# Down products of the experts issued in pairs of chunks, in a two-layer AdaLN transformer kernel on eight cores

**Profiler page.** How to read it: one execution, slowest core, us unless ns; L and a number is a source line. 1 busy time by engine, 2 the same in 40 slices (tenths; PEclk the granted TensorE clock), 3 DMA queues, 4 the chain that set the end, 5 groups by cost and what they waited for, 6 DMA issues and landing times.

```text
span 225.6 us, 4302 instructions; the slowest of 8 cores (223.8 to 225.6 us)
## 1 busy us (share of the span) xinstructions
PE 193.6 (86%) x1633; PEld 151.1 (67%) x1633; DVE 148.1 (66%) x445; ACT 107.6 (48%) x237; POOL 69.4 (31%) x92
## 2 busy tenths in 40 slices
PE   7899786799959999999999999999956968977373
PEld 5795554466535689999999999999942454434241
DVE  0225899857988578765465745764477697874752
ACT  2004455379345654334322433456794498951410
POOL 7144299904856202411400100000026214451110
PEclk9755699589997999999999999999995599979655
DMA  6999111011640301000000000000000000000001
GB/s 134 288 317 331 61 48 46 1 49 50 147 133 0 96 0 49 1 0 3 0 3 0 0 3 1 1 3 0 3 0 0 0 3 0 3 1 3 1 0 47
DMA packets 4853, 10.31 MB, mean 46 GB/s; under 512 B 608, under 2 KB 2016, under 8 KB 4704
## 3 DMA queue, kind: packets, MB, share of 16 engines
q1 hardware_dynamic: 4832, 10.03, 15.2%
HBM read 9.77 MB, written 0.26 MB: 44 GB/s over the span
## 4 chain that ended last, share of the span: by engine, by line
PE 59%; DVE 21%; DMA 6%; ACT 5%; issue 3%; SPq 3%; POOL 1%; DVEq 0%; ACTq 0%
PE bank L917 13%; PE bank L895 7%; PE bank L896 6%; PE bank L897 6%; DMA ratio<-in_gu 6%; DVE negmax L1199 5%; PE bank L796 3%; DVE q_t L1144 3%; PE bank L749 3%; DVE probs L1352 2%; PE bank L672 2%; PE bank L692 2%; PE bank L753 2%; PE bank L747 1%; PE bank L799 1%
## 5 line engine op out<-in xcount | busy, mean ns | idle before, releaser
L895 PE MATMUL bank<-tt_hi,gu_hi 128*128 128x256 f32 x128 | 41.1, 321 | 1.0 <-DVE hidden L1306 0.9
L623 ACT ACTIVATE silu_g<-bank 128x256 f32<-128x256 f32 x64 | 24.1, 388 | 37.4 <-PE bank L897 34.9
L1306 DVE TENSOR_TENSOR hidden<-silu_g,bank 128x256 f32<-128x256 f32 x64 | 26.0, 413 | 17.6 <-ACT silu_g L623 17.3
L917 PE MATMUL bank<-w_down,hidden 128*128 128x128 f32 x256 | 36.4, 275 | 0.1
L896 PE MATMUL bank<-tt_lo,gu_hi 128*128 128x256 f32 x128 | 35.8, 280 | 0.0
L897 PE MATMUL bank<-tt_hi,gu_lo 128*128 128x256 f32 x128 | 35.8, 280 | 0.0
L917 PEld LDWEIGHTS bank<-w_down,hidden 128*128 128x128 f32 x256 | 32.8, 191 | 0.8 <-issue 0.3
L438 POOL TENSOR_SCALAR_AFFINE_SELECT probs<-probs 128x256 f32<-128x256 f32 (+1 forms) x24 | 13.5, 573 | 56.7 <-DVE probs L1352 56.5
L489 POOL TENSOR_TENSOR gu_lo<-ratio,gu_hi 128x512 fp32r<-128x512 f32 x16 | 20.2, 1274 | 25.5 <-ACT gu_hi L630 25.5
L895 PEld LDWEIGHTS bank<-tt_hi,gu_hi 128*128 128x128 f32 x128 | 24.2, 189 | 2.4 <-DVE hidden L1306 1.9
L896 PEld LDWEIGHTS bank<-tt_lo,gu_hi 128*128 128x128 f32 x128 | 24.2, 189 | 0.1
(11 more groups left out here) (212 smaller groups left out, 394.0 us busy)
## 6 DMA issues: line engine op xcount, KB each, us to landing
ratio<-in_gu SPq DMA_DIRECT2D x16, 256.0 KB, 2.8
w_down<-in_L_ffn_down_proj SPq DMA_DIRECT2D x1, 2048.0 KB, 16.9
probs<-in_wd SPq DMA_DIRECT2D x3, 512.0 KB, 6.3
ratio<-in_wmod_b SPq DMA_DIRECT2D x1, 640.0 KB, 11.8
late<-in_late SPq DMA_DIRECT2D x1, 622.0 KB, 10.1
x_in<-in_L_attn_x SPq DMA_DIRECT2D x2, 128.0 KB, 6.9
out<-x_a SPq DMA_DIRECT2D x2, 128.0 KB, 1.9
ratio<-in_wmod_a SPq DMA_DIRECT2D x1, 128.0 KB, 5.5
```

What stands on the lines that cost most here:

```text
L623: act.activation(silu_g[:, c % 2, :], GU[i][c % len(GU[i])][:, 0:T], ACT.Silu).then_inc(silu_done.of(i), 1)
L895: pe.matmul(dst, gu_hi[:, n, c, :], tt_hi[i][:, :], start=True, stop=False, skip_group_check=True)
L917: last = pe.matmul(BOUT[:, t * P:(t + 1) * P], hidden[:, (i * NCH + c) % HIDDEN, t * P:(t + 1) * P], w_down[:, c, :], start=k == 0 and t = ...
L1306: dve.tensor_tensor(hidden[:, (i * NCH + c) % HIDDEN, :], silu_g[:, c % 2, :], GU[i][c % len(GU[i])][:, T:2 * T], ALU.mult).then_inc(hidde ...
```

**Starting point.**

| what | value |
|---|---|
| median of 3 runs | 229.15 us (227.71 to 229.28) |
| the profiled execution's own time | 227.36 us |
| its span (cores 223.8 to 225.6) | 225.6 us |
| TensorE matmul busy | 193.6 us, 86% |
| VectorE busy | 148.1 us, 66% |
| ScalarE busy | 107.6 us, 48% |
| GpSimd busy | 69.4 us, 31% |
| TensorE on the chain that ended last | 59% |
| gate and up products | about 80 to 164 us of the span |
| TensorE busy in 80 to 160 us, four windows of 20 us | 19.68, 19.57, 19.71, 20.00 us |
| granted clock in these windows | 1.00 |

**Task.**

```python
x = L0_attn_x                                    # 16 x 256 x 128
h = _layernorm(x) * (1 + ca) + sa                # adaLN columns of layer 0
x = x + ga * _L0_attn_ref(h, ...)                # 16 heads of 8, causal softmax
h = _layernorm(x) * (1 + cb) + sb
x = x + gb * _L0_ffn_ref(h, ...)
...                                              # layer 1: rational attention, low-rank experts

def _L0_ffn_ref(x, ...):                         # the part that the change touches
    h = x + _layer_norm(x, ln1_g, ln1_b) @ attn_w.T
    t = _layer_norm(h, ln2_g, ln2_b).reshape(-1, H)
    top_vals, top_idx = jax.lax.top_k(t @ gate_w.T, 2)
    ...                                          # comb: softmax of the two, 0 elsewhere
    for e in range(8):
        g = t @ gate_proj[e].T                   # 128 -> 512
        u = t @ up_proj[e].T
        oe = (silu(g) * u) @ down_proj[e].T      # 512 -> 128
        out = out + comb[:, e:e + 1] * oe
    return h + out
```

**Patch.** The TensorE stream issues the down products of two chunks one behind the other, after every second chunk of gate and up products, where it issued one chunk's after most chunks; the condition that held the first chunk of an expert back falls away. On VectorE the accumulation of a finished expert stands one chunk later in the stream, behind the `hidden` product that it preceded. The order strings and the number of steps are unchanged.

```diff
@@ pe_k
                     last.then_inc(gu_done.of(i), 1)
-                    while down + LAG[i] + (down % CH == 0) <= i * NCH + c:
-                        yield
-                        pe_down(pe, *divmod(down, NCH))
-                        down += 1
+                    while down + 1 + LAG[i] <= i * NCH + c:
+                        for _ in range(2):
+                            yield
+                            pe_down(pe, *divmod(down, NCH))
+                            down += 1
@@ dve_k
-                    if c % CH == LAG[i] - 1 and c >= CH:
+                    if c % CH == LAG[i] and c >= CH:
                         yield
                         dve_expert(dve, i, c // CH - 1)
-                    if c == LAG[i] - 1 and i:
+                    if c == LAG[i] and i:
                         yield
                         dve_expert(dve, i - 1, NE - 1)
                         yield from dve_mixed(dve, i - 1)
```

**Predicted.** TensorE was taken to bound the kernel, nearly always busy. Pairs counted 0.0 to 0.2 us, entry 0's waits 3.6 to 4.2 us less about a fifth, entry 1 nothing; 3.0 us was kept, giving 226.2 us, range 224.0 to 229.0.

**Effect.** Slower: a run takes 0.94% more time than it did.

The changed kernel took 230.40 us (median of 15 runs, 229.34 to 231.75), beside 228.73 us for the kernel before on the same chips: ratio 1.0094, 95% interval 1.007 to 1.0117. It is slower by 0.9%, where 226.2 us was predicted, with a range up to 229.0 us. The profiled execution of the changed kernel took 230.78 us with a span of 229.1 us (cores 224.9 to 229.1).

The account below looks back on a forecast made before the run.

Parts of the forecast that it names:

- The named saving is small: On TensorE, issuing down products in pairs, with fewer changes between fp32 and fp32r, saves only 0.0 to 0.2 us.
- In entry 0 the accumulation stands ahead of a hidden product and TensorE waits behind both; this wait of 0.6 us an expert will go: Batch entry 0, chunk 7: wait goes in six or seven experts, 3.6 to 4.2 us, about a fifth already filled; 3.0 kept.
- Entry 1 has four banks and shows no such wait, so nothing is won there, and all behind it starts earlier: Expert stage of batch entry 1: no wait on chunks, so no gain there; everything behind simply starts earlier.
- The way to slower that was named: Later accumulation makes downs or entry 0's second layer wait, 0.3 us in all 16 experts: about 231.5 us; chance of slower 0.07.

**Why the prediction was wrong.**

**The cause.** VectorE's accumulation of an expert was moved one chunk later in both batch entries. At one place in entry 1, expert 3, this put it behind two copies of the second layer (1.38 us) and a hidden product that waits for ScalarE; TensorE's next down product needs the accumulated bank, and TensorE sat idle for 1.96 us at 146 to 148 us. With this one accumulation alone put back the changed kernel took 226.71 us, ratio 0.9928 to before, where the whole change took 230.40 us, ratio 1.0094. With it alone late in the kernel that has the change in entry 0 only, the time was 229.97 us (ratio 1.006) instead of 225.78 us (ratio 0.9895).

**The account.** The stage from the first to the last gate product took 83.4 us before. With the accumulations of entry 1 left in their old place it was 81.2 us: 2.2 us won in entry 0. With all late but that of expert 3, 81.7 to 81.8 us: 0.6 us lost by the others, all of it behind 150 us, in the last experts of entry 1. With all late on the one core that kept its clock, 83.9 us: 2.1 us for expert 3. On most cores whose clock fell, 85.3 to 85.4 us: another 1.5 us. Together -2.2 + 0.6 + 2.1 + 1.5 = 2.0 us. These terms are differences of one length from kernel to kernel, so they must add up to its growth; what can be held against them is the whole time, of which the medians stand 230.40 - 228.73 = 1.7 us apart and the ratio makes 2.2 us. A second reading of the last two terms comes from the kernel with the change in entry 0 only and expert 3 late: its stage grew from 81.1 to 83.3 us on two cores, and by 1.6 us more on the other six.

**"The named saving is small": right.** The forecast was 0.0 to 0.2 us for issuing down products in pairs, with fewer changes between fp32 and fp32r. The pairs alone, with VectorE's stream as before, gave 228.22 us, a ratio of 0.9997 (0.9967 to 1.0027). In the changed kernel the next gate product starts 0.81 us behind a pair and lasts 0.36 us, the figures that the forecast had read from the kernel before.

**"In entry 0 the accumulation stands ahead of a hidden product and TensorE waits behind both; this wait of 0.6 us an expert will go": right mechanism, mis-sized.** An expert of entry 0 fell from 5.20 to 4.61 us. The sum kept 3.0 us, the runs show 2.2 us. The mis-sized term was the share of the waits that other work filled, taken as a fifth: of six or seven waits of 0.6 us, 3.6 to 4.2 us, 2.2 us came back, so two fifths to a half had been filled. From the first pair of down products of one expert to that of the next, with the change in entry 0 only, three of seven distances shrank from 5.20 us to 4.62 or 4.63 us. The other four gave 0.5 us in sum, and just these hold products of entry 1's first layer (core 0 of the kernel before; in order, output projection, mixing product, transposes and expert gate, one row for each of the four):

```profile
88.78 0.71 PE L824 MATMUL bank<-late,y_nt 128*128 128x128 f32 x4
100.25 0.61 PE L857 MATMUL bank<-late,h_t 128*128 128x128 f32 x4
105.44 0.38 PE L661 MATMUL bank<-early,xn 128*128 128x128 f32 x2
110.64 0.51 PE L865 MATMUL bank<-late,rot 128*128 128x8 f32 x4
```

So TensorE had work of its own in these gaps, and that work costs its time once the wait is gone. Also the gain needed no pairs: with VectorE's part alone the stage took 83.8 us on the two cores that kept their clock, against 83.9 us with the pairs.

**"Entry 1 has four banks and shows no such wait, so nothing is won there, and all behind it starts earlier": the step that failed.** That entry 1 had no wait was read rightly, but it was taken to mean that its order is free to change, and the term for entry 1 was put at nothing. It was 2.7 us (2.1 us for expert 3 and 0.6 us for the others), and 1.5 us of lower clock on top. VectorE in the fixed order was looked at around an expert of entry 0, where no long instruction of another stream stands between. In entry 1 the second layer is already interleaved, and one chunk later lies behind its copies. The trace of before had shown the place: the accumulation at 146.41, the copies of 1.39 us at 147.31 right behind it, and a down product at 148.58 that needs the accumulation. The slack there was 148.58 - (146.41 + 0.61) = 1.56 us. In the new order the hidden product comes first, and its SiLU ended at 147.78 + 0.38 = 148.16; with 0.42 us for the hidden product, 1.39 us for the copies and 0.61 us for the accumulation that is 150.58, an estimate from the rows of the kernel before that lies 2.0 us behind the down product at 148.58. The measured wait was 1.96 us. With the change in entry 0 only the kernel took 225.78 us, close to the 226.2 us that was forecast for the whole change.

**The way to slower that was named: right kind, wrong shape.** It had the accumulation late and down products waiting, at 0.3 us in each of 16 experts, with a chance of 0.07. Its 231.5 us does not follow from these figures: 16 x 0.3 = 4.8 us on top of the forecast 226.2 us is 231.0 us, and on top of the 229.15 us before it is 234.0 us. That it lies near the measured 230.40 us is luck. Measured was 2.1 us in one expert, 0.6 us in all the others of entry 1, nothing in entry 0, and a cost that the estimate did not hold at all, the clock: 1.5 us.

**The clock.** With VectorE's part alone, the accumulation late and no pairs, the granted clock was 0.91 on average over 140 to 160 us on six of eight cores, where it had been 1.00 before; on the other two it stayed 1.00 with the same idle time of 1.96 us. In windows of 1 us core 4 of the changed kernel stood at 0.50 from 149 to 151 us, the level of 1.2 GHz, between stretches at 1.00, the level of 2.4 GHz. Sixteen small products of the second layer behind the wait took 1.91 us there, and on five of the six cores just named, instead of 1.06 us. In the four profiled kernels without the idle time (the accumulations of entry 1 in their old place, the change in entry 0 only, the pairs alone, expert 3's accumulation alone put back) no core fell below 1.00 in 140 to 165 us. So the fall follows the wait, and whether a given core is hit is not decided by the kernel alone. The Trainium skill, "TensorE: Matmul & The Clock Gate", section "HAM oscillation — how this bites in real kernels", tells of such a fall: there TensorE waits some 3 to 5 us for a DMA in the middle of a kernel, its clock goes back to half, and the next products run slow. The traces here show the same kind of fall behind a wait that is shorter than that one, 1.96 us, and with another cause than a DMA; it made the same stage 85.2 us instead of 83.8 us on other cores of the same execution.

**What to carry to other kernels.**

Where every engine runs several streams in one fixed order, moving an instruction by one step of its stream moves it past whatever the other streams have at that point: before such a move, list for each occurrence what stands between the old and the new place on that engine, and hold its length against the slack until its reader needs it. A wait that is seen in one phase is worth mending in that phase only; with the change in entry 0 alone this kernel takes 225.78 us, 1% under before, where the change in both entries takes 230.40 us, 0.9% above. A filled pipeline wait gives back only the part that nobody used, so subtract the work that runs in it.

**What was not expected of the hardware.**

One idle stretch of TensorE of 1.96 us, after more than 60 us at the full clock, was followed on six or seven cores of each profiled kernel that had it by a stretch at the lower clock that cost 1.4 to 1.7 us, most of another wait, while the other one or two cores, with the same wait, lost nothing by the clock.

On cores 4 and 5 of the changed kernel a clock between the two levels was granted besides. The window of core 4 from 160 to 165 us, when TensorE was busy throughout:

```profile
160.00:165.00 5.00, 5.00 (x38) 4.87 (x38) 2.39 (x7) 3.39 (x10) 0.00 (x0) 0.81 0.01 3
```

On the chain that ended last a pair of down products took 1.07 us there instead of 0.89 us, and the stage 86.1 us instead of 85.4. Behind the stage the two cores showed at most 0.81 up to 210 us, so the 229.1 us span of this profiled execution, that of core 4, holds some time that is not the change's. What set it off is open: cores 6 and 7 of the same die showed 1.00 in this window. The same page of the Trainium skill, section "Seeing it yourself", tells of a peak-current limiter that takes a whole die to 13/16 of the clock; the level agrees with the 0.81 here, the whole die does not.
